# A running sum of squares kept in PSUM instead of SBUF, in a graph network of two layers

### Which function is being tuned?

```python
# layer 0
e   = mlp(edge_attr_4, W_edge, ...)                 # relu, then normalised over all edges
m   = relu(concat(x[src], x[dst], e) @ W_msg + b_msg)
mu  = mean(m, axis=0); var = mean(square(m - mu), axis=0)
msg = gamma * (m - mu) * rsqrt(var + 1e-5) + beta
x   = layernorm(x + segment_sum(msg, dst) + node_mlp(x))
# layer 1
e   = (relu(concat(x[src], x[dst]) @ Wm1 + bm1) @ Wm2 + bm2) * edge_attr_96
agg = segment_sum(e, dst)
x   = layernorm(x + relu(concat(x, agg) @ Wu1 + bu1) @ Wu2 + bu2)
```

### What was edited?

`acc_sq` (SBUF, 128 x 480) gives way, as the running sum, to `sq_ps`, 384 columns of PSUM bank 1 behind the iota row. Each step's add becomes two: the first four tiles (384 columns), then the fifth (96 columns) onto the first 96 columns, behind a wait for the first. `msg_added` counts twice a step, so the waits on it are doubled. The last reduction folds four tiles instead of five. `sq_ps` is cleared at the start of layer 0's edge stage.

```diff
         iota_ps = ps[:, 1, 0:P]
+        SQ = ST - 1
+        sq_ps = ps[:, 1, P:P + SQ * C]
...
-                        after(act, msg_added, n - 1)
+                        after(act, msg_added, 2 * (n - 1))
                         dequeue(i + (j + AHEAD) // STEPS, (j + AHEAD) % STEPS)
...
-            nc.vector.memset(acc_sum[:, :], 0.0)
-            nc.vector.memset(acc_sq[:, :], 0.0).then_inc(we_ready, 1)
+            nc.vector.memset(acc_sum[:, :], 0.0).then_inc(we_ready, 1)
...
             def add_squares(n, j):
                 dve.wait_ge(msg_squared, n + 1)
-                after(dve, msg_added, n)
-                nc.vector.tensor_tensor(acc_sq[:, :], acc_sq[:, :], pre[:, j, :], ALU.add).then_inc(msg_added, 1)
+                after(dve, msg_added, 2 * n)
+                nc.vector.tensor_tensor(sq_ps, sq_ps, pre[:, j, 0:SQ * C], ALU.add).then_inc(msg_added, 1)
+                dve.wait_ge(msg_added, 2 * n + 1)
+                nc.vector.tensor_tensor(sq_ps[:, 0:C], sq_ps[:, 0:C], pre[:, j, SQ * C:], ALU.add).then_inc(msg_added, 1)
...
                 if k == 1:
                     dve.wait_ge(xT_ready, 3 * NCH)
+                else:
+                    nc.vector.memset(sq_ps, 0.0)
                 link(nc.vector.tensor_copy(iota_ps, iota_i[:, :]))
...
-            dve.wait_ge(msg_added, STEPS * G)
+            dve.wait_ge(msg_added, 2 * STEPS * G)
             nc.vector.tensor_copy(part_sums[:, 0, :], acc_sum[:, 0:C])
-            nc.vector.reduce_sum(part_sums[:, 1, :], acc_sq[:, :].rearrange("p (a c) -> p c a", c=C), AX.X).then_inc(sums_wanted, 1)
+            nc.vector.reduce_sum(part_sums[:, 1, :], sq_ps.rearrange("p (a c) -> p c a", c=C), AX.X).then_inc(sums_wanted, 1)
```

More of the change, by code:

```diff
@@ L1545, in general_start @@
                 if k == 0:
-                    dve.wait_ge(msg_added, STEPS * G)
-                    nc.vector.memset(acc_sq[:, :], 0.0)
+                    dve.wait_ge(msg_added, 2 * STEPS * G)
+                    nc.vector.memset(sq_ps, 0.0)
                     nc.vector.memset(acc_sum[:, :], 0.0)
@@ L1592, in general_tile @@
                     own(nc.vector.tensor_tensor(u, message, message, ALU.mult))
-                    own(nc.vector.tensor_tensor(acc_sq[:, 0:C], acc_sq[:, 0:C], u, ALU.add))
+                    own(nc.vector.tensor_tensor(sq_ps[:, 0:C], sq_ps[:, 0:C], u, ALU.add))
                 dve.wait_ge(gen_t, by(T_STEPS, k, t, T_STEPS[k]))
```

### Where does the old version spend its time?

The page is one execution under the profiler, slowest core; times in us unless marked ns, Lnnn a source line. Parts: engine busy times, 40 slices in busy tenths (PEclk is TensorE's granted clock), DMA queues, the critical chain, the costliest instruction groups (busy, mean ns, idle before and its releaser), DMA issues.

```text
span 8511.3 us, 193724 instructions
## 1 busy us (share of the span) xinstructions
PE 7019.3 (82%) x67398; PEld 6687.1 (79%) x67398; DVE 3534.0 (42%) x7738; ACT 3331.1 (39%) x5408; POOL 6041.2 (71%) x6268
## 2 busy tenths in 40 slices
PE   6777799999987878777758888888888888888886
PEld 6566699999987777777658888888788888888886
DVE  2799966666653333333432222222222222222223
ACT  3677766666653443434332222222222222222223
POOL 4777777777777777777317777777777777777771
PEclk9999999999987777777659999999999999989997
DMA  4443355555544444444323333333333333333332
GB/s 138 126 111 101 87 145 149 149 148 150 149 135 122 121 120 119 120 120 121 94 83 82 84 83 83 83 83 83 83 83 83 83 83 83 83 82 84 83 83 84
DMA packets 801578, 890.42 MB, mean 105 GB/s; under 512 B 394030, under 2 KB 696542, under 8 KB 801542
## 3 DMA queue, kind: packets, MB, share of 16 engines
q1 hardware_dynamic: 433140, 388.34, 15.7%
q0 software_dynamic: 200000, 307.60, 15.2%
q10 hardware_dynamic: 168402, 194.03, 8.0%
HBM read 679.86 MB, written 209.45 MB: 104 GB/s over the span
## 4 chain that ended last, share of the span: by engine, by line
POOL 62%; issue 25%; DMA 9%; PE 1%; ACT 1%; SPq 1%; DVE 1%; POOLq 1%; ACTq 0%; DVEq 0%
POOL grows L629 62%; DMA grows<-source_rows,idx 3%; DMA idx<-in_src 2%; DMA dest_rows<-v_st 2%; DMA y_ch<-h_rows 1%; DMA gathered_queue<-grows 1%; DMA xs<-in_x 1%; SPq L415 0%; POOLq L620 0%; ACT xs L1196 0%; PE ps L667 0%; PE ps L651 0%; ACT u_st L1196 0%; DVE r L1315 0%; POOLq L627 0%
## 5 line engine op out<-in xcount | busy, mean ns | idle before, releaser
L629 POOL DMA_INDIRECT grows<-source_rows,idx x6250 | 6038.6, 966 | 2301.3 <-issue 1959.2
L765 PE MATMUL ps<-hm,onehot 128*128 128x97 f32 (+1 forms) x12500 | 1784.5, 294 | 319.4 <-ACT hm L1135 319.3
L765 PEld LDWEIGHTS ps<-hm,onehot 128*128 128x128 f32 x12500 | 1646.6, 208 | 344.4 <-ACT hm L1135 344.0
L875 PE MATMUL ps<-onehotT,win 128*96 128x128 bf16 x9375 | 1142.0, 236 | 663.7 <-DMA grows<-source_rows,idx 615.0
L875 PEld LDWEIGHTS ps<-onehotT,win 128*96 128x96 bf16 x9375 | 970.9, 136 | 734.4 <-issue 428.3
L1502 DVE TENSOR_TENSOR hm<-ps,pre 128x480 f32<-128x480 f32 x625 | 411.3, 658 | 2550.6 <-PE ps L885 2537.9
L877 PE MATMUL ps<-ident,grows 128*96 128x128 f32 x6250 | 1425.8, 314 | 0.0
L1095 ACT COPY onehotT<-ps 128x640 bf16<-128x640 bf16 x1252 | 859.2, 686 | 1290.9 <-PE ps L757 1262.4
L1436 DVE TENSOR_TENSOR onehot<-ps,rel 128x640 f32<-128x640 f32 x1254 | 1030.2, 822 | 312.9 <-PE ps L765 308.8
L1218 ACT ACTIVATE heT<-ps 96x640 f32<-96x640 f32 x625 | 437.5, 700 | 1806.6 <-PE ps L877 1790.0
L1065 ACT ACTIVATE heT<-ps,cols 96x640 f32<-96x640 f32 x1251 | 963.2, 790 | 189.0 <-DVE ea L1383 165.7
(11 more groups left out here) (163 smaller groups left out, 5671.0 us busy)
## 6 DMA issues: line engine op xcount, KB each, us to landing
gathered_queue<-grows SPq DMA_DIRECT2D x625, 240.0 KB
pre<-gathered_queue ACTq DMA_DIRECT2D x625, 240.0 KB
pre<-in_edge_attr SPq DMA_DIRECT2D x625, 240.0 KB
grows<-source_rows,idx POOLq DMA_INDIRECT x6250
idx<-in_src SPq DMA_DIRECT2D x1250, 2.5 KB
eas<-in_edge_attr ACTq DMA_DIRECT2D x251, 50.0 KB
source_rows<-u_st SPq DMA_DIRECT2D x40, 234.4 KB
win_ld<-dest_rows ACTq DMA_DIRECT2D x126, 72.0 KB
```

The source lines that it names most:

```text
L629: pool.indirect_dma_start(out=grows[:, j, t * C:(t + 1) * C], out_offset=None, in_=srows[k], in_offset=bass.IndirectOffsetOnAxis(ap=idx[:, ...
L765: last = nc.tensor.matmul(ps[:, 6, 0:WIDTH[k]], onehot[:, j, t * P:(t + 1) * P], hm[:, j, t, 0:WIDTH[k]], start=False, stop=(j == STEPS - ...
L875: nc.tensor.matmul(o, win[:, m * C:(m + 1) * C], onehotT[:, j, t * P:(t + 1) * P], start=(m == 0), stop=False)
```

### What were the times without the change?

| | before |
|---|---|
| device time, median of 3 | 8495.26 us (8476.35 to 8498.5) |
| the profiled execution | 8513.02 us, span 8511.3 us |
| PE busy | 7019.3 us, 82% |
| PE weight loads busy | 6687.1 us, 79% |
| GpSimd busy (L629, 6,250 gathers: 6038.6 us, 966 ns each) | 6041.2 us, 71% |
| DVE busy | 3534.0 us, 42% |
| ACT busy | 3331.1 us, 39% |
| L1474, the add into acc_sq, 625 times | 408.9 us, 654 ns each |
| chain of waits | GpSimd L629 62%, issue 25%, DMA 9% |
| granted PE clock, 1500 to 2200 us and 3000 to 4100 us | 1.00 and 0.75 |

### What happened to the run time?

Run time went down by 1.2%.

The changed kernel takes 8388.54 us (median of 4, 8388.08 to 8391.51), the kernel before, run beside it, 8496.54 us (8476.35 to 8498.5): 108 us less, a ratio of 0.9879 with a 95% interval of 0.9862 to 0.9896.

A forecast was written before the change was run, and what follows sets the result against it. The prediction took GpSimd's serial gathers to bound layer 0's edge stage: 49 + 63 = 112 us of excess, less a fifth for attribute instructions, leaves about 90 us gain. Forecast 8,404 us, between 8,372 and 8,442.

The forecast's parts named there:

- GpSimd's gathers set the end, one behind another: Layer 0's edge stage, about 1,230 to 4,150 us: gathers are 62% of the chain of waits, issue time 25%.
- the SBUF add holds the gather and an add with one input in PSUM does not: Layer 0's add of squares: gather 1.31 us behind the all-SBUF add, 0.95 us overlapping an add out of PSUM.
- a hold lasts as long as the two overlap: Layer 0's edge stage: the all-SBUF add of the squares seems to hold a gather up throughout their overlap.
- 112 us of excess in the edge stage: Layer 0's gather time above layer 1's pace: 49 us over about 950 us plus 63 us over about 1,950 us.
- a fifth of it left to the SBUF-only casts and adds of the attributes: Share of the 112 us excess put down, by their lengths, to the attributes' small instructions, so not gained.
- about 90 us of gain: What remains of the 112 us after the attributes' fifth, all taken to be on the path.
- The rival named as the strongest: PSUM add still holds gathers, longer DVE chain delays queue loads in first 950 us; near 8,530 us; chance of slower 0.03.
- DVE's longer chain costs nothing: DVE pays 0.25 us more, 625 times, 160 us, but is idle that long in every step; no cost at the end.

### Why was the prediction right, and where its sizes were off?

The main cause of the measured outcome: the add of the squares had both of its inputs in SBUF, and each gather of GpSimd that started more than 0.04 us behind the add's start was held back until the add was nearly over. GpSimd's gathers set the end of layer 0, so taking 110 us of stretch from them (126.8 us before, 17.0 after) took 108 us from the time. With only that input moved to PSUM (one add, 480 columns, 654 ns as before, output still in SBUF, a constant in place of the running sum) the kernel took 8388.83 us against 8388.54 for the change and 8490.43 for the kernel before beside it.

**That GpSimd's gathers set the end, one behind another.** Right. With the adds left out, 519 us less work for DVE, the time was 8391.48 us against 8388.54. The chain of waits after still gives the gathers 64% and their issue 25%.

**That the SBUF add holds the gather and an add with one input in PSUM does not.** Right, and now shown: with the changed kernel's two adds given both inputs in SBUF and the output in PSUM the kernel took 8420.82 us, with one input in PSUM and the output in SBUF 8387.5 us. The Trainium skill, "SBUF — State Buffer", section "Who interferes with whom", says that a DVE instruction with two SBUF inputs contends with a GpSimd instruction that reads SBUF. The gather takes its indices from the SBUF tile `idx`, and the trace agrees (1.24 us against 0.94); no run here shows whether it is that read which is held. The same page of the Trainium skill, section "SBUF: two separate sides", says that whoever starts first has the port pair for the whole instruction and the other blocks fully. For the add the trace agrees but for the last 0.13 us. For the gather it does not: in the kernel before, 37 adds started within 0.04 us of a gather's start, on either side of it. In 34 of these pairs the gather was not stretched, and the add took up to 0.73 us in place of 0.65; a gather that starts 0.05 us or more ahead of an add leaves it at its usual length. So a gather holds an add up for less than 0.1 us and not for its own 0.94 us; the measurement decides.

**That a hold lasts as long as the two overlap.** Nearly. It ends about 0.13 us before the add does, and there is none where the gather started first. This was not used as a number in the sum, which took the excess from the gather pace.

**The size: 112 us of excess in the edge stage, a fifth of it left to the SBUF-only casts and adds of the attributes, about 90 us of gain.** The 112 us was right: in the kernel before, the gathers that started inside the add of the squares were stretched by 111.6 us in sum from 1,230 us on, and over all of layer 0 110 us of stretch went. The fifth, 22 us, was the mis-sized term: after the change the edge stage's gathers take 949.0 ns on average from 1,300 to 2,200 us and 944.3 from 2,300 to 4,000, against 943.8 in layer 1, so 718 x 5.2 ns + 1,361 x 0.5 ns, some 4 to 5 us, is all that the attributes' instructions cost there. In the kernel before it was 1.7 us: they run once in five steps, and of their 468 runs only 58 had a gather start inside them. Their share cannot be read from their length. Hence 108 us where 91 was predicted.

**The rival named as the strongest, that the add into PSUM would still hold the gathers and the longer chain of DVE delay the loads of the queue, with an end near 8,530 us.** It did not come. In the changed kernel 215 gathers started inside the first add, more than 0.12 us before its end, and took the median on average.

**That DVE's longer chain costs nothing.** Right: 563 + 266 ns and 0.04 us between them, 0.22 us more a step where 0.25 was estimated, and none of it in the time, which was no shorter, at 8391.48 us, with both adds left out.

**What the prediction did not see:** that the split had an effect of its own as long as the sum was in SBUF. With two SBUF adds the kernel took 8422.82 us, 67 us below the kernel before, since the first add is shorter (553 ns) and since fewer adds fell on a gather's start (31% where it was 64%). With one SBUF add of full length and a filler behind it, it took 8450.65 us, so the shift in time alone is worth about 40 of these 67. Beside an input in PSUM both are worth nothing.

### What carries over to other kernels?

Where GpSimd's indirect gathers set the pace, look at the spread of their durations: a median of 0.95 us with 390 of 3,125 above 1.0 us is a collision, and the timeline beside a long one names the DVE instruction. If it is an add with both inputs in SBUF, give it one input in PSUM; here that was enough, whether it wrote SBUF or PSUM and at 384 and 480 columns alike. A single input in SBUF is not safe for every instruction: the casts of the attributes hold gathers too, as shown below. Don't size such a collision from instruction lengths or take a kernel's collision rate as fixed: a filler of 0.27 us on DVE changed it from 64% to 49%.

### What did the runs show of the hardware that was not expected?

- Whichever starts first holds the other, but for very different times. A gather that starts 50 to 500 ns behind a 654 ns add with two SBUF inputs is stretched until 0.13 us before the add's end. Where the two start within 0.04 us of each other, the gather keeps its 0.95 us and the add grows by up to 0.08 us. This is the kernel before:

```profile
2559.22 0.73 DVE L1474 TENSOR_TENSOR acc_sq<-acc_sq,pre 128x480 f32<-128x480 f32 x1 [1.46 <-ACT pre L1140]
2559.26 0.95 POOL L629 DMA_INDIRECT grows<-source_rows,idx  x1 [0.30 <-issue]
```

- A cast with a single SBUF input and its output in SBUF holds a gather as well, until about 0.14 us before its end. In the run with the input in PSUM and the output in SBUF, 40 of the 47 gathers that started inside this cast from 1,230 us on took over 1.0 us:

```profile
1324.98 0.31 DVE L1383 CAST ea<-ea_r 128x300 bf16<-128x300 f32 x1
1325.03 1.06 POOL L631 DMA_INDIRECT grows<-source_rows,idx  x1 [0.30 <-issue]
```

- The adds were not spread evenly over the gathers' period of 1.25 us: 64% caught one where 42% would by chance.
- A two-input add takes nearly the same time whichever memory its operands are in: 654 ns for 480 columns with both inputs in SBUF and with one in PSUM; for 384 columns 551 to 553 ns with the output in SBUF and 560 to 562 with the output in PSUM, over all of layer 0.
- The median gather is 947 ns in the profiled executions of some kernels and 944 in those of others, among them kernels that differ only in an output's place (two SBUF adds 947, the same with output in PSUM 944); why is open. Over 6,250 gathers 3 ns is 19 us, about as much as the profiled execution of the kernel before (8513.02 us) was above its median.
